# Weight preparation by products on TensorE, one order per engine, and products split in two parts

### What is the reference?

```python
def ref(x):                                   # [2, 1024, 128]
    x = x + linear_attention(LN(x))           # 16 heads of 8
    x = x + ffn(LN(x))
    x = x + chunked_attention(LN(x))          # width 256, chunks of 128
    return x + ffn(LN(x))                     # same weights as the first ffn

def linear_attention(x):
    q, k, v = elu(x @ Wq.T) + 1, elu(x @ Wk.T) + 1, x @ Wv.T     # by head
    out = q @ (k.T @ v) / (q @ k.sum(rows) + 1e-6)
    return out @ Wo.T

def chunked_attention(x):
    q, k, v, gate = x @ Wq + bq, x @ Wk + bk, x @ Wv + bv, sigmoid(x @ Wg + bg)
    local = softmax(causal(q @ k.T) / 16) @ v                     # inside a chunk
    cross = q @ (sum of k.T @ v over the chunks before)
    return ((local + cross) * gate) @ Wo + bo

def ffn(x):
    w = top 2 of softmax(x @ gate_w.T) over 10 experts, 8 of them real, renormed
    z = x @ lora_A.T                                              # 8 experts x rank 16
    return x @ base_w.T + base_b + 2 * (z * w) @ lora_B
```

### What does the change do?

Inputs are laid out ahead of the launch: weights with the input feature on the partitions and packed into four arrays, x and the result with each partition's rows together, biases in one vector. Centring, for the first linear weights and the ffn weights too, is a product with the matrix `centre`; biases of the chunked attention are added by VectorE while it reads the product. Each engine has a list of its own, and the bank of every fill is written in TensorE's list. Base and low-rank products of an ffn are two stages on one bank, and so are the cross and the local products of the attention. The first group of x is loaded, normalised and transposed in two halves, and the last group of the last ffn is finished and stored in two halves.

```diff
-ORDER = [... stats0:0 norm0:0 stats0:1 xT0:0 w_lin:0 norm0:1 k:0 w_ffn:0 q:0 stats0:2 stats0:3 xT0:1 ...
+PE_TEXT = """
+w_lin:0@0 w_qk:0@1 xT0h:0@2 xT0h:1@3 w_m:0@4 k:0@5 w_ffn:0@6 xT0:1@7 w_vg:0@0 q:0@2 k:1@1 q:1@3 kx:0@5 xT0:2@6
...
+hT0:0@2 rden:2@6 kvo:1@7 lora0:0 hT0:1@0 rden:3@2 lin_out:2@3 lin_out:3@4 xT1:2@7 lora0:1 z0:2@5 xT1:3@0
...
+z1:1@3 wT:3 val:4@5 val:6@6 val:7@0 att_out:2@1 att_out:3@2 xT3:2@7 hT1:1@5 hT1:0@6 xT3:3@0 z1:2@3 z1:3@1
+base1:2@7 base1:0@5 base1:1@6 lora1:1 hT1:2@0 lora1:0 lora1:2 hT1:3@3 base_last:1@4 base_last:0@1 lora_last:0
+lora_last:1
+"""
+ACT_ORDER = stages("""
+w_lin:0 norm0h:0 norm0h:1 xT0h:0 xT0h:1 norm0:1 k:0 w_ffn:0 xT0:1 norm0:2 norm0:3 k:1 q:1 xT0:3 xT0:2 kx:0 w_m:0
+q:0 k:3 k:2 kxT:0 den:0 q:2 den:1 widen:0 kvo:0 widen:1 q:3 xT1:0 kx:1 xT1:1 z0:0 z0:1 den:2 exps0:0 kxT:1 den:3
...
+DVE_ORDER = stages("""
+stats0h:0 stats0h:1 stats0:1 w_qk:0 stats0:2 stats0:3 k_feature:0 w_vg:0 k_feature:1 q_feature:1 kxT:0
...
+choose1:1 val:4 val:6 val:7 weigh1:1 att_out:2 stats3:2 att_out:3 stats3:3 choose1:2 choose1:3 weigh1:2 weigh1:3
+ffn_out1:1 ffn_out1:0 ffn_out1:2 last:0 last:1
+POOL_ORDER = stages("""
+pads:0 heads:0 stats0h:0 stats0h:1 ones:0 stats0:1 w_out:0 stats0:2 w_lora:0 stats0:3 causal:0 bias1:0 bias1:1
...
+bias3:0 args1:0 pick1:0 grams:3 bias3:1 stats3:1 args1:1 pick1:1 bias3:2 stats3:2 bias3:3 stats3:3 args1:2
+pick1:2 args1:3 pick1:3
...
@@ sync @@
-            load_x(0)
-            sp.dma_start(wa_in[:, 0, :], a_wq).then_inc(wa_loaded, 16)
-            sp.dma_start(wa_in[:, 1, :], a_wk).then_inc(wa_loaded, 16)
...
+            for h in range(2):
+                sp.dma_start(xs[:, half(h), :], x[:, half(h), :]).then_inc(x_in[h], 16)
             for g in range(1, GROUPS):
...
@@ scalar @@
+            act.dma_start(wa_in[:, :], w_lin).then_inc(wa_loaded, 16)
+            act.dma_start(qk_in[:, :], w_qk_in).then_inc(qk_loaded, 16)
+            act.dma_start(vgo_in[:, :], w_vgo).then_inc(vgo_loaded, 16)
+            act.dma_start(wf_in[:, :], w_ffn).then_inc(wf_loaded, 16)
...
@@ vector @@
-                elif stage == "w_lin":
-                    dve.wait_ge(wa_loaded, 64)
-                    centre_rows(0, wa_in[:, 0:3, :], wa_centred)
+                elif stage == "w_qk":
+                    dve.wait_ge(qk_loaded, 16)
+                    dve.wait_ge(filled["w_qk"], 1)
+                    dve.scalar_tensor_tensor(w_qkT[:, :, :],
+                                             qk_in[:, 2 * D:2 * D + 4].unsqueeze(2).broadcast_to([P, 4, P]), BIAS_SHARE,
+                                             tiles_of("w_qk", 0), ALU.mult, ALU.add).then_inc(emptied["w_qk"], 1)
...
@@ tensor @@
                 if stage == "w_lin":
-                    pe.wait_ge(wa_loaded, 64)
-                    pe.wait_ge(wa_centred, 1)
-                    transposes("w_lin", 0, lambda i: wa_in[:, i, :])
-                    pe.wait_ge(emptied["w_lin"], 1)
+                    pe.wait_ge(wa_loaded, 16)
+                    pe.matmul(take("w_lin", 0)[:, 0:3 * P], centre[:, :], wa_in[:, 0:3 * P], start=True,
+                              stop=True).then_inc(filled["w_lin"], 1)
...
-                    pe.matmul(dst, centre[:, :], wb_in[:, 2:4, :], start=True, stop=False)
-                    pe.matmul(dst, share_row[:, :], bias_row[:, 2:4, :], start=False,
+                    pe.matmul(take("w_vg", 0), centre[:, :], vgo_in[:, 0:2 * D], start=True,
                               stop=True).then_inc(filled["w_vg"], 1)
...
-                    for half in range(4):
-                        w, rows = half // 2, slice(P * (half % 2), P * (half % 2) + P)
-                        cols = dst[:, P * half:P * half + P]
-                        pe.matmul(cols, wb_in[:, w, rows], centre[:, :], start=True, stop=False)
-                        last = pe.matmul(cols, bias_row[:, w, rows], share_row[:, :], start=False, stop=True)
+                    for rows in range(4):
+                        last = pe.matmul(dst[:, P * rows:P * rows + P], qk_in[:, P * rows:P * rows + P], centre[:, :],
+                                         start=True, stop=True)
...
-                elif stage in ("ffn_out0", "ffn_out1"):
-                    pe.wait_ge(emptied[f"hT{stage[7]}"], n + 1)
+                elif stage in ("base0", "base1"):
+                    x_rows = f"xT{2 * int(stage[4]) + 1}"
...
                     for t in range(TG):
-                        i, cols = TG * n + t, dst[:, P * t:P * t + P]
-                        pe.matmul(cols, xT[:, i, :], wf[:, 2, :], start=True, stop=False)
-                        last = pe.matmul(cols, hT[:, i, :], wf[:, 3, :], start=False, stop=True)
+                        pe.matmul(dst[:, P * t:P * t + P], xT[:, TG * n + t, :], base_w, start=t == 0, stop=False)
...
+                elif stage in ("lora0", "lora1"):
...
+                    for t in range(TG):
+                        last = pe.matmul(bank(f"base{f}", n)[:, P * t:P * t + P], hT[:, TG * n + t, :], lora_b,
+                                         start=False, stop=t == TG - 1)
                     last.then_inc(filled[stage], 1)
...
+                elif stage == "cross":
+                    pe.wait_ge(emptied["u"], ACT_NTH["u", n])
+                    dst = take("cross", n)
...
+                            pe.matmul(dst[:, P * t:P * t + P], gram[:, i, :], uT[:, i, :], start=first, stop=False)
...
+                elif stage == "wT":
+                    pe.wait_ge(emptied["pT"], ACT_NTH["pT", n])
...
+                        last = pe.matmul(bank("cross", n)[:, P * t:P * t + P], xn[:, i, 0:P], pT[:, i, :],
+                                         start=False, stop=t == TG - 1)
```

More of the change, by code:

```diff
@@ L40 @@
 TB = TILES // B
+LAST = GROUPS - 1
 H = 16
@@ L63 @@
[L63 to L90, removed]
@@ L91, with stages @@
-KINDS = list(dict.fromkeys(fill[0] for fill in FILLS))
-BANK, BEFORE = {}, {}
-holder = {}
[L95 to L102, removed]
+def stages(text):
+    return [(item.split(":")[0], int(item.split(":")[1])) for item in text.split()]
@@ new lines, with counts, reader @@
+pick1:2 args1:3 pick1:3
+""")
+def counts(order):
+    seen, nth = {}, {}
+    for stage, n in order:
+        seen[stage] = nth[stage, n] = seen.get(stage, 0) + 1
+    return nth
+PE_NTH, ACT_NTH, DVE_NTH, POOL_NTH = counts(PE_ORDER), counts(ACT_ORDER), counts(DVE_ORDER), counts(POOL_ORDER)
+LAST_READ = {"z0": "weigh0", "z1": "weigh1", "base0": "ffn_out0", "base1": "ffn_out1", "cross": "wT", "base_last": "last"}
+def reader(kind, n):
+    return LAST_READ.get(kind, kind), n
+BEFORE = {}
+holder = {}
@@ L106, with hybrid_block @@
+for fill in PE_ORDER:
+    if fill in BANK:
+        span = range(BANK[fill], BANK[fill] + (2 if fill[0] in ("z0", "z1") else 1))
+        BEFORE[fill] = list(dict.fromkeys(holder[i] for i in span if i in holder))
+        for i in span:
+            holder[i] = reader(*fill)
 INPUT_OF = {1: "lin_out", 2: "ffn_out0", 3: "att_out"}
-def hybrid_block(nc, x, a_wq, a_wk, a_wv, a_wo, b_wq, b_bq, b_wk, b_bk, b_wv, b_bv, b_wg, b_bg, b_wo, b_bo,
-                 base_w, base_b, gate_w, lora_a, lora_b, out):
+def hybrid_block(nc, x, w_lin, w_qk_in, w_vgo, w_ffn, bias, out):
@@ L117, in sem @@
             return ctx.enter_context(nc.semaphore(name))
[L120 to L128, removed]
+        wa_in = sb("wa_in", [P, 4 * P])
+        wa = sb("wa", [P, 3, P])
+        wf_in = sb("wf_in", [P, ZW + 2 * P])
+        wf = sb("wf", [P, ZW + P])
+        qk_in = sb("qk_in", [P, 2 * D + 4])
+        vgo_in = sb("vgo_in", [P, 3 * D])
+        bias_all = sb("bias_all", [P, 2 * D + 2 * P])
         w_vg = sb("w_vg", [P, 2, D])
@@ L231, in hybrid_block @@
         pool_step = sem("pool_step")
-        x_tok = x.rearrange("b (t p) d -> p (b t) d", p=P)
-        out_tok = out.rearrange("b (t p) d -> p (b t) d", p=P)
         def grams_before(i):
-            return i // TB * (TB - 1) + i % TB
+            seen = 0
+            for stage, n in POOL_ORDER:
+                if stage == "grams":
+                    for j in range(TG * n, TG * n + gram_tiles(n)):
+                        seen += 1
+                        if j + 1 == i:
+                            return seen
         def gram_tiles(g):
@@ L245, in group, with half @@
             return slice(TG * g, TG * g + TG)
+        def half(h):
+            return slice(2 * h, 2 * h + 2)
         block = ctx.enter_context(nc.Block())
@@ L250, in _ @@
         def _(sp):
-            def load_x(g):
-                sp.dma_start(xs[:, group(g), :], x_tok[:, group(g), :]).then_inc(x_in[g], 16)
-            load_x(0)
-            sp.dma_start(wa_in[:, 0, :], a_wq).then_inc(wa_loaded, 16)
-            sp.dma_start(wa_in[:, 1, :], a_wk).then_inc(wa_loaded, 16)
-            for g in range(1, GROUPS):
[L258 to L271, removed]
+            for h in range(2):
+                sp.dma_start(xs[:, half(h), :], x[:, half(h), :]).then_inc(x_in[h], 16)
```

(129 more changed lines are left out.)

357 lines of the change are left out of this document (195 added, 162 removed).

### What does the profiler show before the change?

The page is one execution under the profiler, slowest core; times in us unless marked ns, Lnnn a source line. Parts: engine busy times, 40 slices in busy tenths (PEclk is TensorE's granted clock), DMA queues, the critical chain, the costliest instruction groups (busy, mean ns, idle before and its releaser), DMA issues.

```text
span 120.1 us, 2369 instructions
## 1 busy us (share of the span) xinstructions
PE 108.4 (90%) x754; PEld 91.5 (76%) x754; DVE 81.5 (68%) x376; ACT 63.9 (53%) x165; POOL 55.9 (47%) x105
## 2 busy tenths in 40 slices
PE   6965999999999599989999799999999999999670
PEld 6964557988999599967769676986895959888660
DVE  0359640509989999899997465672675976788960
ACT  4046959898445424478794974965444420441300
POOL 6149990000049950746429931059935091858000
PEclk9999999999999999999999999999999999999999
DMA  1995130000000000000000000000000000000074
GB/s 48 261 232 139 48 40 5 0 3 0 0 0 5 3 0 0 0 3 8 0 0 0 0 0 5 0 0 0 0 5 0 3 0 0 0 5 0 11 215 124
DMA packets 6867, 3.49 MB, mean 29 GB/s; under 512 B 1402, under 2 KB 6792, under 8 KB 6856
## 3 DMA queue, kind: packets, MB, share of 16 engines
q1 hardware_dynamic: 6424, 2.95, 9.3%
q0 software_dynamic: 144, 0.27, 1.2%
q10 hardware_dynamic: 288, 0.13, 0.5%
HBM read 2.30 MB, written 1.05 MB: 28 GB/s over the span
## 4 chain that ended last, share of the span: by engine, by line
PE 60%; DVE 18%; POOL 7%; DMA 4%; ACT 4%; issue 3%; SPq 1%; POOLq 0%; DVEq 0%; ACTq 0%
PE ps L642 15%; PE ps L647 12%; PE ps L637 8%; DMA xs<-in_L_attn_a_x 4%; POOL rstd L298 4%; PE ps L740 3%; PE ps L708 3%; PE ps L778 3%; DVE st L485 3%; ACT xn L400 3%; PE ps L781 3%; DVE xs L512 3%; PE ps L752 2%; PE ps L753 2%; PE ps L793 2%
## 5 line engine op out<-in xcount | busy, mean ns | idle before, releaser
L297 POOL TENSOR_SCALAR rstd<-mv 128x4 f32<-128x4 f32 x16 | 3.7, 231 | 44.9 <-DVE mv L490 44.8
L298 POOL TENSOR_TENSOR rstd<-rstd,half_neg 128x4 f32<-128x4 f32 x16 | 17.2, 1078 | 1.3
L485 DVE BATCH_NORM_STATS2 st<-xs 128x6 f32<-128x128 f32 x64 | 13.8, 280 | 5.3 <-DMA xs<-in_L_attn_a_x 5.2
L382 ACT ACTIVATE xT<-ps 128x512 f32<-128x512 f32 x16 | 9.5, 599 | 6.4 <-PE ps L637 6.2
L752 PE MATMUL ps<-wf,xT 128*128 128x128 f32 x64 | 12.5, 277 | 0.0
L753 PE MATMUL ps<-wf,ke 128*128 128x128 f32 x64 | 12.4, 275 | 0.0
L512 DVE SCALAR_TENSOR_TENSOR xs<-ps,rstd,xs_bias 128x128 f32<-128x128 f32 x32 | 8.9, 343 | 2.7 <-POOL xs_bias L321 1.6
L321 POOL TENSOR_TENSOR xs_bias<-xs,base_all 128x512 f32<-128x512 f32 x8 | 10.2, 1273 | 0.8 <-DVE xs L519 0.8
L618 DVE SCALAR_TENSOR_TENSOR gated<-gate,ps 128x512 f32<-128x512 f32 x8 | 5.5, 687 | 7.4 <-PE ps L642 7.4
L752 PEld LDWEIGHTS ps<-wf,xT 128*128 128x128 f32 x64 | 9.7, 192 | 0.0
L753 PEld LDWEIGHTS ps<-wf,ke 128*128 128x128 f32 x64 | 9.7, 192 | 0.0
(11 more groups left out here) (140 smaller groups left out, 281.5 us busy)
## 6 DMA issues: line engine op xcount, KB each, us to landing
xs<-in_L_attn_a_x SPq DMA_DIRECT2D x4, 256.0 KB, 5.2
out<-xs SPq DMA_DIRECT2D x4, 256.0 KB, 2.3
wb_in<-in_L_attn_b_Wq SPq DMA_DIRECT2D x1, 128.0 KB
wb_in<-in_L_attn_b_Wk SPq DMA_DIRECT2D x1, 128.0 KB
wb_in<-in_L_attn_b_Wv SPq DMA_DIRECT2D x1, 128.0 KB
wb_in<-in_L_attn_b_Wg SPq DMA_DIRECT2D x1, 128.0 KB
w_out<-in_L_attn_b_Wo POOLq DMA_DIRECT2D x1, 128.0 KB, 2.6
wa_in<-in_L_attn_a_Wv ACTq DMA_DIRECT2D x1, 64.0 KB, 2.8
```

Source lines behind the costliest of these rows:

```text
L298: pool.tensor_tensor(rstd[:, n, t], rstd[:, n, t], half_neg[:, :], ALU.pow).then_inc(rstd_made[n], 1)
L382: act.activation(dst, tiles_of(kind, n) if src is None else src, ACT.Copy).then_inc(emptied[kind], 1)
L485: dve.bn_stats(st[:, n, i, :], xs[:, i, :]).then_inc(tile_stats, 1)
```

### How long did it take before?

| | |
|---|---|
| median of 2 runs | 122.89 us (121.72 to 124.05) |
| profiled execution | 121.84 us, span 120.1 us |
| TensorE matmul | 108.4 us busy (90%), 754 instructions |
| VectorE | 81.5 us (68%), 376 |
| ScalarE | 63.9 us (53%), 165 |
| GpSimd | 55.9 us (47%), 105 |
| granted TensorE clock | 0.998 of full speed |

### What was expected?

TensorE was taken to set the pace, as long as ScalarE does not take over. Gains of 3.5 us at the front, 1 us in the middle and about 3 us at the end sum to 7.5 us, leaving 115.4 us, range 111.5 to 119.5 us.

### Faster or slower?

Run time went down by 5.4%.

| | before | after |
|---|---|---|
| median | 123.99 us (10 runs, 120.93 to 125.18) | 114.72 us (11 runs, 114.32 to 115.40) |
| profiled execution | 121.84 us, span 120.1 us | 114.72 us, span 112.9 us |
| TensorE matmul busy | 108.4 us (90%), 754 instructions | 105.4 us (93%), 740 instructions |

The ratio is 0.9459, with a 95% interval of 0.9409 to 0.9509. It leaves out executions of the kernel before whose mean granted clock was low, which its median holds; the medians are 9.3 us apart, the two profiled spans 7.2 us.

The account below looks back on a forecast made before the run.

Parts of the forecast that it names:

- front: Start of the kernel: weight products dropped, halved or moved ahead of the first k product, x arriving earlier; 3.5 us counted.
- middle: Between front and end: product counts stay, new orders can only fill gaps in TensorE's stream; 1 us in all.
- end: Last ffn: base products made during earlier waits, last group halved, 0.5 to 0.9 us of products left behind; about 3 us.
- 3.5 of 5.3 us: Front: 4.8 us off TensorE plus 0.5 us earlier x, cut to 3.5 since ScalarE keeps about 19 us of work.
- the other half of that step: Front: TensorE is busy all the time from 20 to 30 us, so matmul time taken out comes off the end.
- The counted gaps: Middle: 0.85 us in which TensorE is not busy between 60 and 80 us, which the new orders can fill.
- 0.5 us were forecast: Start: estimated gain from the first half of x arriving earlier than the 256 KB that landed at 7.36 us.

### Why was the prediction right?

The time was forecast at 115.4 us and measured at 114.72 us; the sum of the gains was 7.5 us and the profiled spans differ by 7.2 us (120.1 to 112.9). TensorE does set the pace, and most of what was taken off its stream came off the end. But that the sum fits so well is luck in part: its terms were off in both directions (front 1.1 us too low, middle and end 0.7 us each too high), and one cause was not seen. The gains were read at full clock and taken off 122.89 us, the median of two runs of the kernel before of which one took 121.72 and the other 124.05 us; taken off the profiled 121.84 us the same sum gives 114.3 us.

**Main cause.** The change is faster because TensorE, which sets the pace, gets through the work of the front sooner: the first residual addition begins at 27.9 instead of 32.5 us, 4.6 of the 7.2 us. That is 0.8 us of earlier start of the first k product, 1.05 us and 3.33 us of weight products no longer behind it, less 0.6 us of one new wait for the k features. With the five bias products put back alone the changed kernel took 116.94 us and its first residual addition began 2.8 us later. With them put back, the query and key weights late and the base products late it took 123.77 us, as much as the kernel before, but an estimated 3.4 us of that are lost by the granted clock.

**Front, up to the first residual addition: 3.5 us forecast, 4.6 us measured.** The step that missed is its reason for counting only 3.5 of 5.3 us, that ScalarE would become the last to be ready: TensorE got one new wait of 0.6 us there, for the k features that VectorE makes from ScalarE's copies. And the other half of that step, that matmul time taken out of a busy stretch comes off the end, holds only in part for the kernel before by itself: without its bias products (their arithmetic left out) it waited 3.0 us in their place, for k features that ScalarE had read late. It took 122.01 us beside 124.09 us, but about 1.4 us less at the same mean clock of 0.986, and in its trace the products, 2.7 us long, are worth an estimated 0.5 us from the first k product to the output of the linear attention. In the changed kernel they cost 2.8 us of the front. There GpSimd issues no transfers and the rows are scaled earlier; which of its differences makes the rows ready in time was not tried singly. With the changed kernel's instructions in the old common order the first residual began at 29.2 us: 3.3 us of the front come from the instructions, 1.3 us from the orders. Of the 5.3 us the product of the query with the key weights (0.4 us) does not belong to the front: before the change it ran at 45.8 us.

**Middle: 1 us forecast, 0.3 us measured** (69.7 to 69.4 us between the first residual and the last addition of the chunked attention). The counted gaps did close: TensorE was idle for 1.7 us of this part instead of 2.6 us, and busy 19.98 of 20 us instead of 19.15 between 60 and 80 us. But its matmul time there rose from 67.1 to 67.7 us, although the product of the query with the key weights (0.45 us) had moved out of it; why was not tried. The new orders bring the first addition of the chunked attention 8.0 us sooner (69.5 for 77.5 us) and the last only 4.9 us (97.3 for 102.2 us).

**End: 3 us forecast, 2.3 us measured.** The mechanism is right, the size was not. With each base product put back directly ahead of its low-rank product, 115.88 us were measured, only 1.2 us more: TensorE waited 1.5 us for the weighed rows instead of filling 2.7 us with base products. The old common order with the halves kept leaves 17.3 us behind the last addition of the chunked attention, for 17.9 before and 15.6 after, so orders bring 1.7 us and the halved group with the rest 0.6 us. Over the whole span, at full clock, the instructions bring 3.5 us (120.1 to 116.6 us) and the orders 3.7 us (116.6 to 112.9 us).

**What was not in the forecast: the granted clock.** It was reckoned from a trace at full clock (0.998 in the mean). Most executions of the kernel before run below that: 24 of the 28 timed beside the experiments had a mean clock of 0.954 to 0.986. In one of 124.78 us the clock was 0.50, that is 1.2 GHz instead of 2.4, from 19.6 to 23.1 us, behind one-row bias products, and from 43.5 to 46.9 us; together they cost 3.0 us. The changed kernel showed a mean clock of 0.992 to 1.000 in every execution. That is why the medians lie 9.3 us apart and the profiled spans 7.2: some 2.1 us of the gain between medians is clock. The Trainium skill, page "TensorE: Matmul & The Clock Gate", section "What's actually happening", says that the array runs at 1.2 or 2.4 GHz, depending on how busy TensorE has been recently, and that the moment of a change varies from run to run. The two levels and the variation agree with these traces. It gives the lower level to an idle array; by that the first fall would not be expected, as TensorE was matmul-busy 1.00 of each microsecond from 14 to 20 us. Here the measurement decides.

With the one-row products back and the query and key weights behind the value and gate weights, the changed kernel had a mean clock of 0.972 in all 10 executions; in the one traced it fell to half at 16.3 us. With the old common order, in which these weights stand at the same place but without one-row products, four of four executions kept 0.998 to 1.000. With the query and key weights late but no one-row products four of four kept the full clock, and with one-row products but the query and key weights ahead of the first k product three of four. So the one-row products in the stream between 13 and 19 us go with the fall there. No run takes them alone out of the kernel with three parts undone, and they are not the only way to it: in the kernel before a wait of 3.0 us in their place did it too. What lets the clock fall near 43 us was not tried; with the old common order a wait of 1.1 us behind the denominators left it at 1.00.

**The start.** Inputs laid out in long rows need 2,171 packets instead of 6,867, and the rate in the best slice of the span rose from 261 to 403 GB/s. Weights and biases came by 19 transfers before (the text on the kernel before says 20), mostly of 64 and 128 KB, and come by five of 197 to 384 KB now. The Trainium skill, page "DMA: Bandwidth & Descriptors", section "Bandwidth", has the measured rate of loads issued by GpSimd rise with their size; here, with loads issued mostly by SyncE and ScalarE, the trace agrees in direction. It brought little: the first k product starts 0.8 us earlier (10.40 for 11.22 us), where 0.5 us were forecast, and 1.3 us earlier (9.93 us) when the query and key weights do not stand ahead of it.

### What carries over to other kernels?

Matmul time in a dense stretch is worth its length only if the rows behind it are ready: look for the engine that reads the next product, and in its order for what stands ahead. Here the same five products were worth an estimated 0.5 us of the front before the change and 2.8 us of it after, 2.2 us of the kernel's time. Keep one-row products (contraction over one partition) out of the stream when another engine reads the product anyway, and judge a kernel by the spread of its granted clock too. Work that needs no result of a long routing chain belongs ahead of it in TensorE's order, and is worth the wait it fills, not its own length.

### What did the runs show of the hardware?

- The granted clock fell to half while TensorE was matmul-busy without a break: behind five one-row products in 4.4 us, among full ones, in the kernel before (124.78 us), and within them, at 16.3 us, in the changed kernel with three parts undone, whose 10 executions all had a mean of 0.972. With the weights at the same place but no one-row products four executions kept 0.998 to 1.000. Neither ten more idle products in the waits of the first 11 us (a mean of 0.954 to 0.967 in three of four executions) nor the one-row products taken out of the kernel before (a 3.0 us wait instead, clock 0.50 from 22 to 24 us) kept it up.
- Bias products put back (2.2 us), query and key weights late (0.5 us) and base products late (1.2 us) gave 9.1 us together instead of the 3.9 us of their sum, an estimated 3.4 us of it by 6.8 us at half clock.
- Four products of 128 columns take 0.9 us in a row (14.14 to 15.03 us with the query and key weights late); alternating with four one-row products the eight took 3.33 us, 0.42 us each. One-row products thus cost 2.4 us here, not only their own 1.7.
- From the last addition to the end of the span the changed kernel needs 2.9 us, with its base products late 2.4 us; why was not tried.
